# Adding the far value sets on VectorE instead of GpSimd and TensorE, with normalisations and hidden units one step earlier

**Profile.** How to read it: one execution, slowest core, us unless ns; L and a number is a source line. 1 busy time by engine, 2 the same in 40 slices (tenths; PEclk the granted TensorE clock), 3 DMA queues, 4 the chain that set the end, 5 groups by cost and what they waited for, 6 DMA issues and landing times.

```text
span 679.2 us, 18495 instructions; the slowest of 8 cores (673.5 to 679.2 us)
## 1 busy us (share of the span) xinstructions
PE 637.7 (94%) x5978; PEld 447.1 (66%) x5978; DVE 484.3 (71%) x816; ACT 380.7 (56%) x897; POOL 337.7 (50%) x469
## 2 busy tenths in 40 slices
PE   1999799999999999999999999999999999998895
PEld 1585376776767676675767667676767767675553
DVE  4303558686777878788577767677677888886875
ACT  2254256656474755657465565657575565646543
POOL 4000535455256785759663041426347585998500
PEclk9999899999999999999999999999999999999995
DMA  8999822444454264344635454354535345433313
GB/s 184 166 164 204 157 47 50 110 126 84 136 94 136 69 125 125 63 142 71 147 79 121 130 102 138 71 145 94 156 63 152 84 93 124 83 95 49 109 33 139
DMA packets 142188, 75.74 MB, mean 112 GB/s; under 512 B 129359, under 2 KB 129487, under 8 KB 142096
## 3 DMA queue, kind: packets, MB, share of 16 engines
q1 hardware_dynamic: 136368, 65.58, 40.7%
q0 software_dynamic: 5728, 8.98, 8.9%
HBM read 35.29 MB, written 16.78 MB: 77 GB/s over the span
## 4 chain that ended last, share of the span: by engine, by line
PE 69%; DMA 11%; DVE 7%; issue 4%; ACT 3%; another core or an unknown queue 3%; SPq 2%; POOL 1%; DVEq 0%; ACTq 0%; POOLq 0%
PE p_job L936 26%; PE p_job L1029 12%; PE p_job L952 11%; DMA s_wqkv<-wqkv 7%; PE p_sc L970 6%; PE p_o L990 4%; PE p_o L1020 3%; DMA s_xT<-s_xn 2%; PE p_job L1101 2%; DMA s_oT<-s_obuf 2%; PE p_o L1009 1%; ACT s_pm L719 1%; DVE s_ebuf L467 1%; DVE s_pm L475 1%
## 5 line engine op out<-in xcount | busy, mean ns | idle before, releaser
L404 POOL TENSOR_TENSOR s_tmp<-s_vaug,s_sct 128x264 bf16<-128x264 bf16 x248 | 163.7, 693 | 172.9 <-PE p_o L1020 169.8
L936 PE MATMUL p_job<-s_xT,s_wqkv 128*128 128x256 bf16 x2048 | 242.6, 272 | 5.8 <-DMA s_xT<-s_xn 3.7
L475 DVE TENSOR_TENSOR s_pm<-s_pm,s_mask 128x512 bf16<-128x512 bf16 (+1 forms) x256 | 142.5, 558 | 129.1 <-ACT s_pm L719 127.6
L936 PEld LDWEIGHTS p_job<-s_xT,s_wqkv 128*128 128x128 bf16 x2048 | 194.7, 98 | 31.1 <-issue 7.7
L719 ACT ACTIVATE s_pm<-p_sc 128x512 bf16<-128x512 f32 (+1 forms) x256 | 148.0, 581 | 55.2 <-PE p_o L990 50.7
L381 POOL TENSOR_TENSOR s_x<-s_x,s_bpb 128x256 f32<-128x256 f32 x128 | 101.8, 829 | 126.0 <-DVE s_bpb L580 67.6
L952 PE MATMUL p_job<-s_wqkv,s_xT 128*128 128x512 bf16 x512 | 120.7, 379 | 1.7 <-DVE s_x L513 0.9
L1029 PE MATMUL p_job<-s_wproj,s_oT 128*128 128x512 bf16 x480 | 114.8, 382 | 3.8 <-DMA s_oT<-s_obuf 3.7
L970 PE MATMUL p_sc<-s_qZ,s_kT 128*128 128x256 bf16 x496 | 95.8, 273 | 1.2 <-ACT s_pm L719 1.1
L692 ACT ACTIVATE s_qT<-p_job,s_col 128x256 bf16<-128x256 f32 x128 | 53.6, 470 | 72.6 <-PE p_job L936 69.2
L952 PEld LDWEIGHTS p_job<-s_wqkv,s_xT 128*128 128x128 bf16 x512 | 46.9, 97 | 48.4 <-issue 2.3
(11 more groups left out here) (113 smaller groups left out, 517.5 us busy)
## 6 DMA issues: line engine op xcount, KB each, us to landing
s_x<-x SPq DMA_DIRECT2D x32, 512.0 KB, 4.7
y<-s_x SPq DMA_DIRECT2D x31, 512.0 KB, 3.6
s_qZ<-s_qT SPq DMA_DIRECT2D x60, 128.0 KB, 3.0
s_wqkv<-wqkv POOLq DMA_DIRECT2D x3, 2048.0 KB, 35.2
s_wproj<-wproj POOLq DMA_DIRECT2D x1, 2048.0 KB, 65.0
s_xT<-s_xn SPq DMA_TRANSPOSE x59, 3.1
s_bpb<-bproj SPq DMA_DIRECT2D x1, 512.0 KB, 15.6
y<-s_x SPq DMA_DIRECT2D x2, 256.0 KB, 2.2
```

What stands on the lines that cost most here:

```text
L404: pool.tensor_mul(far_set(t, j, w0, 4 * SLOT), vaug[:, v0 + w0:v0 + w0 + 4 * SLOT], view(sct, (t % TPC) * 48 + j * 16 + 4 * g, (1, 4), (0, ...
L475: dve.tensor_tensor(pm[:, p0:p0 + w], pm[:, p0:p0 + w], mask[:, 0:w], OP.min).then_inc(m_mask)
L936: t = pe.matmul(b[:, k * CH:(k + 1) * CH], wqkv[:, w:w + 128], xT[:, x0:x0 + CH], start=(k == 0 and d == 0), stop=(k == 1 and d == NDC - 1))
```

**Starting point.**

| | before |
|---|---|
| time, median of 3 (lowest to highest) | 681.67 us (680.59 to 683.43) |
| profiled execution: time, span of the slowest core | 680.73 us, 679.2 us |
| granted TensorE clock of the cores | 0.987 to 0.992 |
| PE busy over the span | 637.7 us (94%) |
| DVE busy | 484.3 us (71%) |
| ACT busy | 380.7 us (56%) |
| POOL busy | 337.7 us (50%) |
| stretch 235 to 270 us (35 us, sets of three): PE, DVE, ACT, POOL busy | 34.60, 29.77, 20.15, 25.11 us |

**Computes.**

```python
def _L0_attn_ref(x, W_qkv, b_qkv, W_proj, b_proj):      # 16 heads of 64
    qkv = (x @ W_qkv + b_qkv).reshape(B, T, 3, H, Dh)
    q, k, v = ...
    attn = jnp.einsum('bhtd,bhsd->bhts', q, k) * scale
    mask = fenwick_mask(T)          # i sees i, i-1, i-2, i-4, ..., and some i+..., cut to the lower triangle
    attn = jax.nn.softmax(jnp.where(mask[None, None], attn, -jnp.inf), axis=-1)
    out = jnp.einsum('bhts,bhsd->bhtd', attn, v)
    return out @ W_proj + b_proj

def _L0_ffn_ref(x, Win, bin_, W1, b1, W2, b2, Wout, bout):   # 64 channels, 16 hidden units each
    s = jnp.einsum('btd,dm->btm', x, Win) + bin_
    h = jax.nn.relu(s[..., None] * W1 + b1)
    g = jnp.einsum('btmh,mh->btm', h, W2) + b2
    return jnp.einsum('btm,md->btd', g, Wout) + bout

x = x + _L0_attn_ref(_layernorm(x), ...)
x = x + _L0_ffn_ref(_layernorm(x), ...)
```

**Modification.**

- `far_sum` is new: on VectorE, in steps 4 and 7 for tile 2n and in steps 14 and 15 for tile 2n+1, it adds the second and then the third set to the first, a whole set in one instruction of 128 x 1056 bf16, once GpSimd has written them. It is done for the tiles below 29 that have more than one set: 8 tiles with two sets (4 to 7, 20 to 23) and 13 with three (8 to 15, 24 to 28), 34 additions.
- GpSimd adds the third set only for tile 29 (before: four instructions of 264 columns in each of 14 tiles).
- `far_add` reads one set of those 21 tiles in place of two (three matmuls less in each) and waits for the sums. Tiles 29 to 31 are as before.
- The normalisations of the first layer norm (`ln1_norm`) move on VectorE from steps 12 and 13 to 11 and 12, before `far_qk` of step 12, and on ScalarE `ln1_rstd` goes ahead of `far_exp` in step 11.
- ScalarE computes the eight hidden units as four in step 12 and four in step 13, in place of three, four and one in steps 12, 13 and 14.

```diff
-FARV = [sum(len(far_of(u)) + (len(far_of(u)) == 3 and u < NTL - 2) for u in range(t)) for t in range(NTL + 1)]
+FARD = [sum(max(0, len(far_of(u)) - 1) for u in range(min(t, NTL - 3))) for t in range(NTL + 1)]
+FARV = [sum(len(far_of(u)) + (len(far_of(u)) == 3 and u == NTL - 3) for u in range(t)) for t in range(NTL + 1)]
...
-                if len(offs) == 3 and t < NTL - 2:
+                if len(offs) == 3 and t == NTL - 3:
                     for g in range(4):
                         w0 = g * 4 * SLOT
                         pool.wait_ge(m_fv, 4 * FARV[t] + 9 + g)
...
+            def far_sum(t, j):
+
+                if j > FARD[t + 1] - FARD[t]:
+                    return
+                dve.wait_ge(m_fv, 4 * (FARV[t] + j + 1))
+                if j > 1:
+                    dve.wait_ge(m_fd, FARD[t] + j - 1)
+                dve.tensor_tensor(far_set(t, 0, 0, VA_W), far_set(t, 0, 0, VA_W), far_set(t, j, 0, VA_W),
+                                  OP.add).then_inc(m_fd)
...
+                    if s in (4, 7):
+                        far_sum(TPC * n, 1 + s // 7)
...
+                    if n and s in (11, 12) and ahead:
+                        ln1_norm(n + 2, s - 11)
                     if s == 12 and nxt:
                         far_qk(TPC * (n + 1) + 1, 1)
                         far_qk(TPC * (n + 1) + 1, 2)
-                    if n and s in (12, 13) and ahead:
-                        ln1_norm(n + 2, s - 12)
                     if s in (13, 14):
                         resid1(TPC * n, s - 13)
+                    if s in (14, 15):
+                        far_sum(TPC * n + 1, s - 13)
...
                     if s == 11 and nxt:
-                        far_exp(TPC * (n + 1))
                         if ahead and n:
                             ln1_rstd(n + 2)
+                        far_exp(TPC * (n + 1))
...
-                            for ic in range(3):
+                            for ic in range(4):
                                 hidden(n - 1, ic)
...
-                    if s in (13, 14) and prev:
-                        for ic in (range(3, 7) if s == 13 else (7,)):
+                    if s == 13 and prev:
+                        for ic in range(4, 8):
                             hidden(n - 1, ic)
...
             def far_add(t):
-                n = min(2 if t < NTL - 2 else 3, len(far_of(t)))
+                n = (1 if t < NTL - 3 else 2 if t == NTL - 3 else 3) if len(far_of(t)) == 3 else min(1, len(far_of(t)))
                 if not n:
                     return
                 pe.wait_ge(m_fv, 4 * FARV[t + 1])
+                if FARD[t + 1]:
+                    pe.wait_ge(m_fd, FARD[t + 1])
```

More of the change, by code:

```diff
@@ L199, in build_program @@
         m_ltr, m_lta, m_ltd, m_hd = sem("last_tr"), sem("last_act"), sem("last_dve"), sem("hidden_dve")
+        m_fd = sem("far_sets_added")
         m_xb, m_fv = sem("x_bias"), sem("far_values")
```

**Outcome.** Change in run time: -0.35%.

| | before | after |
|---|---|---|
| time, median (lowest to highest) | 681.45 us (679.93 to 683.43), 9 runs | 679.65 us (678.38 to 763.52), 9 runs |
| ratio after / before | | 0.9965, 95% interval 0.9950 to 0.9981 |
| profiled execution: time, span of the slowest core | 680.73, 679.2 us | 678.78, 677.2 us |
| median span of the cores of each die | 677.5, 677.6 us | 675.9, 675.4 us |

A forecast was written before the change was run, and what follows sets the result against it. TensorE was taken to bound the kernel, busy 34.60 of 35 us in the stretch of three sets. Terms: -9.5 (matmuls) - 3 (waits) + 4.4 (additions) = -8.1 us, giving 673.6 us, range 667 to 681.

The forecast's parts named there:

- waits for the transposed layer norm: Head of a stage: TensorE waits 3.7 us in all; normalisation a step earlier should remove most, 3 us.
- VectorE's additions: 34 additions of 0.7 to 1.1 us; 0.4 us comes back in each of eleven even tiles with sums, 4.4 us.
- 21 sets of matmuls less: far_add on TensorE: one set of three matmuls less in each of 21 tiles, 0.45 us each, 9.5 us saved.
- hidden units one step earlier: Step 12: four hidden units delay one exponential by about 0.6 us, inside two steps of slack; no gain counted.
- the one that counted the earlier normalisation as pure gain: Normalisation a step (some 2.2 us) earlier on VectorE: removes 3 us of TensorE's waits at the head of stages.
- steps 14 and 15 have the room, step 7 is tight: VectorE's additions: room at steps 14 and 15; at step 7 only 0.36 us idle between masks.
- all of it in a full stream: TensorE, busy 34.60 of 35 us: the removed matmuls of 21 tiles all shorten the span, 9.5 us.
- The strongest opposite case: VectorE falls behind, every mask and o_norm late: 1.2 us lost in each of 21 tiles, 694 us; slower had 0.11.

The follow-up runs named there:

- the shifts alone: Against the kernel before: normalisations, rstd and hidden units one step up, GpSimd and TensorE adding as before; 676.10 us, 0.9927 of before.
- The sums alone: Against the changed kernel: ln1_norm, ln1_rstd and hidden units back in their old steps, sums on VectorE and shorter far_add kept; 676.51 us, 0.9941 of before.
- the two runs behind this split: Changed kernel with second normalisation behind far_qk: all 34 additions left out, 670.31 us (0.9798); only the even tiles' left out, 672.64 us (0.9826).

**Why the prediction was wrong.**

The forecast was 673.6 us in a range of 667 to 681, by 9.5 us fewer matmuls, 3 us fewer waits for the transposed layer norm and 4.4 us given back by VectorE's additions. The kernel took 679.65 us, 0.9965 of before, inside the range but with under a third of the forecast gain. A stage is 256 tokens in two tiles, worked off in 16 steps; of its two tiles the even one has its far value sets added by TensorE in step 9, the odd one in step 1 of the next stage. By these stages and steps the terms came out like this (us, stages 1 to 14):

| term | forecast | measured |
|---|---|---|
| 21 sets of matmuls less | -9.5 | -6.0 |
| waits for the transposed layer norm (stages 6, 7, 13) | -3 | -3.4 |
| VectorE's additions | +4.4 | +5.4 to 5.7 |
| normalisation ahead of the products | 0 | +5.0 to 5.3 |
| hidden units one step earlier | 0 | -4.1 |

They sum to -2.5 to -3.1. Another 1.4 us, forecast by no term, were saved in the first steps of stages 5 and 14, and in the kernel with the shifts alone too. Stages 1 to 14 together were 541.3 - 537.6 = 3.7 us shorter.

**The main cause is a place in VectorE's queue that the forecast did not price.** The change puts the second layer-norm normalisation of a stage ahead of two products of q and shifted k (`far_qk`) in step 12. TensorE needs these products in step 14, and in the kernel before the last of them ended 0.6 us ahead of the eight matmuls that read it (274.88 against 275.48). The normalisation takes 1.21 us, and in the changed kernel TensorE waits for the last product once in each of seven stages, 4.3 us in all against 0.9. With nothing altered but the order of these instructions (the normalisation behind the products, all else of the change kept) the wait is zero and the kernel takes 673.75 us, 0.9892 of before: the order alone costs 5.0 us of stage time (and 5.0 us from 678.78, the median of the undisturbed executions after, to 673.75), more than half of the 7.4 us that the change brings without it. That 673.75 is so near to the forecast 673.6 us is luck: in it 3.5 us too much forecast for the matmuls and 4.1 us not forecast for the hidden units nearly cancel.

**The step that failed is the one that counted the earlier normalisation as pure gain.** It looked at who would be served sooner, TensorE at the head of the stage (3 us of waits gone: right, they fell to zero), and not at who would be served later. VectorE takes its instructions in the order of the program in every timeline here, so a step up for one instruction is a delay of its length for every one that it passes. The room of those was to be read in the same timeline: the start of the reader less the end of the writer, 0.6 us in five of the seven stages. In the other two, with 1.6 and 1.9 us of room, the products also became longer, 2.35 us for two in place of 1.29, because the earlier normalisations let GpSimd start its bias additions beside them. The test that the forecast made of lateness, "steps 14 and 15 have the room, step 7 is tight", was made for the additions alone.

**Counting the waits for the transposed layer norm as the gain of the shift was also too simple.** The sums alone, with the normalisations in their old steps, left 0.4 us of them: the transpose that had taken 4.99 us to land took 3.05 us there. These waits hung on a slow landing, and either half of the change lost them; what made it slow stays open. Each half alone made the kernel 0.6 to 0.7% faster (676.5 and 676.1 us), and both together, in the order given, 0.35%.

**Fewer matmuls: 6.0 us in place of 9.5, a second step that failed.** The forecast took 0.45 us from one place in step 9 and multiplied it by 21 tiles, "all of it in a full stream". In the eleven even tiles it holds, 5.0 us. In the ten odd tiles, in step 1, the matmuls behind came only 0.21 us sooner, because ScalarE had not yet copied the bank that they write, and 0.11 us of that was lost again in step 2: 0.10 us each, 1.0 us. The stream was full there, but its next inputs and banks came no sooner. And with the normalisation ahead of the products a part of the 6.0 us was lost again further on: beside the shifts alone, leaving out the matmuls (and the additions with them) shortened the kernel by only 3.0 us (676.10 to 673.14), as TensorE, sooner at the products, waited for them 4.8 us in place of 2.1.

**The hidden units: a gain of 4.1 us that the forecast put at nothing.** It looked only at the exponential that four hidden units in step 12 would delay. In the kernel before the eighth unit, computed in step 14, came late for its matmuls in step 15 (0.30 us in the longest waits, most of the others under 0.15 us), and with all eight computed by step 13 step 15 was 0.1 to 0.5 us shorter in every stage. This move was never run alone, but the rows name the hidden unit as what ended the wait, and step 15 gains about 4 us in all six kernels that have the shifts, where the sums without them gain 0.4 us.

**The price of the additions: about right in size, and mostly in place.** 4.4 us were forecast at the even tiles. Leaving out the even tiles' additions shortened stages 1 to 14 by 4.6 us. The way was the one behind the normalised output (its waits rose from 1.5 to 3.6 us) and its transpose (from 0 to 1.4 us) more than the sum itself (0.8 us, once, in stage 14). The odd tiles' additions, forecast as free, cost 1.1 us. An addition took 0.70 us as its median, at the low end of 0.7 to 1.1. The times of the two runs behind this split have intervals that overlap, so it rests on the traces.

**The strongest opposite case did not come.** That was 694 us, with every mask and normalised output late. In the changed kernel VectorE was still idle before a mask, waiting for ScalarE, 102 times, and TensorE waited for a mask 5 times, 2.3 us. The loss sat in a few places of VectorE's queue. How long an instruction there takes depends on GpSimd: `far_qk` took 0.69 us alone and 1.11 to 1.18 us beside it in the changed kernel too, and in step 12 GpSimd was at work, so the products that TensorE waited for were long ones. The Trainium skill's page "SBUF — State Buffer", section "Who interferes with whom", tells that a VectorE instruction with two SBUF inputs contends with a GpSimd instruction that reads SBUF; the trace agrees, with these numbers.

**What stays open.** The step of the hidden units was moved only together with the normalisations, so their two effects are told apart by the steps in which they fall and not by a run. And stage 0, in which the two kernels do the same work, was 39.9 us in the profiled execution after and 38.6 before. In the profiled executions of the other kernels it was 37.9 to 40.0 us, so this 1.3 us is no effect of the change that can be shown (see the last section).

**What to carry over.**

When an instruction is moved up in the queue of an engine, list what it passes and, for each, the time between its end and the start of its reader in the trace of the kernel before; where this is less than the length of the mover, the move makes a wait. Look also at what the mover releases on other engines: here that made the passed products longer. Price work that is taken from a full engine at every place where it stands, by what the next instruction reads and writes: here one set was worth 0.45 us in one step and 0.10 us in the other. A list of waits hides those that are short and come often; 4 us of this kernel lay in a step whose listed waits were 0.6 us, and only the time from step to step showed them. And test the halves of a change apart and together: two halves of 0.6 to 0.7% came to 0.35% through a conflict that one exchange of instructions removes.

**What the runs showed of the hardware.**

The granted clock of TensorE dips shortly after the start, close to two waits of TensorE, 1.60 us for weights and 3.46 us for the first transpose of `s_obuf`, that end at 70.91 and 80.43 us in the changed kernel. In 60 to 95 us it was 0.95 before and 0.90 after on the slowest cores, where both kernels run the same work:

```profile
60.00:95.00 35.00, 29.98 (x224) 17.57 (x223) 22.34 (x43) 13.98 (x34) 14.65 (x20) 0.95 0.72 142
```

```profile
60.00:95.00 35.00, 29.16 (x205) 16.79 (x204) 20.74 (x37) 13.06 (x31) 14.66 (x20) 0.90 0.78 137
```

(The first is the kernel before, the second the changed one; the columns are the stretch, its length, busy time and instructions of PE, PEld, DVE, ACT and POOL, the granted clock, the DMA share and GB/s.) That is 3.4 us at half of full speed (1.2 of 2.4 GHz) against 6.8. Between cores of one kernel it differs as well: in the changed kernel core 0 had no dip there and was done in 670.8 us, the other seven had 6.8 us of it and took 673.1 to 677.2 us. Over all eight profiled executions stage 0 took 38.0 us as the median of the 28 cores with 3.4 us at half speed and 40.0 us as that of the 35 with 6.8 us, whichever the kernel. So a difference of 2 us between spans of single cores says nothing of a kernel; medians over cores and stages did.

An addition of two bf16 rows of 1056 took 0.70 us alone (0.68 to 1.23 over the 34). The Trainium skill's page "VectorE: DVE Perf Modes", section "The perf-mode tier table", gives 1224 ns for 2048 bf16 elements of such an operation; an estimate from that page, scaled by the length, is 0.63 us, and the trace is near it.
